# Eight-layer attention and expert kernel: finer hand-over at the dense expert blocks and the attention openings

### What is the reference?

```python
# g1 (g3 is alike, with biases): attention with a leaky relu
Wh = h @ W
e = leaky_relu((Wh @ a1)[:, None] + (Wh @ a2)[None, :], 0.2)
e = where(adj > 0, e, NEG);  out = softmax(e, axis=-1) @ Wh
# g2: the same without the leaky relu
# f1: dense mixture of 8 experts, hidden 256, the 2 best count
gate_scores = x @ Wg + bg
_, idx = top_k(gate_scores, 2);  mask = one_hot(idx, 8).sum(axis=-2)
h = gelu(einsum('td,edh->teh', x, W1) + b1);  y = einsum('teh,ehd->ted', h, W2) + b2
out = einsum('ted,te->td', y, mask)
# f3: dense mixture of 8 experts, hidden 128, the 2 best weighted by their softmax;
#     the normed tokens themselves are added too
# f2: 64 experts, computed sparsely (tokens are sent to rows by expert)
# every layer: x = x + layer(layernorm(x))
```

### What does the change do?

In f1 and f3 the gate logits go to one bank of accumulators (bank 6). The products `hidden` and `outputs` of the first round start right after the logits; the transposes of the combine weights and the bias products are placed between the steps of the first round (at steps 1 and 4, and 2 and 5), in banks 6 and 7, and the bias is added to the residual by chunk between the experts' adds. In f3 the add of the normed tokens moves ahead of the logits.

In g1 and g3 the exponentials of the per-tile factors come before those of the row factors; the relu and the weights of key tile 0 are made in four quarters; only the values of tiles 0 and 1 are made before them, the other 14 after; the projections of a chunk follow its copy, and reciprocals and residual adds follow chunk by chunk.

In g2 the values and their three slices are made in four groups of four tiles, with the first two roundings to bf16 on ScalarE, and the first column block of the attention waits for one group at a time.

```diff
@@ -73,7 +73,14 @@
     for stage, n in dict(veps=NQ, rstd=NQ, lg_ps=NQ, xnt=NQ, acc=NC).items():
         counts[stage]["f2"] = n
     counts["acct"]["g2"] = NQ
+    counts["xv"] = {"g1": 4, "g2": 2 * T // VG, "g3": 4}
+    for stage in ("rel", "q"):
+        counts[stage] = {p: T + NC - 1 for p in ("g1", "g3")}
+    for stage in ("high", "rest", "mid"):
+        counts[stage] = {p: T // VG for p in ("g0", "g2")}
     del counts["iota"]["f2"]
+    for p in EXPERTS:
+        counts["acc"][p] = NC
     for stage, n in dict(gap=1, gap_exp=1).items():
         counts[stage] = {p: n for p in ("f2", "f3")}
     for stage, n in dict(w0=24, w1=24, y_ps=NC, y=NC).items():
@@ -427,7 +434,7 @@
                     sp.wait_ge(*at("f2.out_ps", s + 1))
                     weights(e, b)
 
-                sp.wait_ge(*at("g2.xs", PARTS))
+                sp.wait_ge(*at("g2.xs", T // VG))
                 for b in range(9):
                     weights(b, b)
                 sp.wait_ge(*at("x_done", 5))
@@ -537,7 +544,7 @@
                                         pattern=[[1, P]], channel_multiplier=-1).then_inc(S("f2.consts"), 1)
 
             def sparse_consts():
-                pool.wait_ge(*at("g2.xv", 2))
+                pool.wait_ge(*at("g2.xv", 2 * T // VG))
                 link(nc.gpsimd.memset(ONES64[0:E2, :], 1.0))
                 nc.gpsimd.affine_select(out=TRI[0:E2, :], in_=ONES64[0:E2, 0:E2], compare_op=ALU.is_ge, fill=0.0, base=0,
                                         pattern=[[1, E2]], channel_multiplier=-1).then_inc(S("f2.consts"), 1)
@@ -765,26 +772,33 @@
                 if g != 2:
                     for c in range(NC):
                         mm(PS[:, c, :], WA1B[:, 0, :], XNT[:, c * CH:(c + 1) * CH], start=True, stop=True).then_inc(S(f"{ph}.abc_ps"), 1)
-                    pe.wait_ge(*at(f"{ph}.gbc", NC))
                     pe.wait_ge(*at(f"{ph}.xv", 2))
                     for j in range(T):
-                        pe.wait_ge(*at(f"{ph}.q", j + 1))
+                        if j:
+                            pe.wait_ge(*at(f"{ph}.q", j + NC))
+                        if j == 1:
+                            pe.wait_ge(*at(f"{ph}.xv", 4))
                         for c in range(NC):
+                            if j == 0:
+                                pe.wait_ge(*at(f"{ph}.gbc", c + 1))
+                                pe.wait_ge(*at(f"{ph}.q", c + 1))
                             last = mm(PS[:, c, :], XV[:, j, :], QT[:, j % 2, c * CH:(c + 1) * CH], start=(j == 0), stop=(j == T - 1))
                         last.then_inc(S(f"{ph}.q_used"), 1)
                 else:
                     return
                 pe.wait_ge(*at(f"{ph}.wx", 2))
-                pe.wait_ge(*at(f"{ph}.acct", NC))
                 for t in range(T):
-                    mm(PS[:, (4 + t // 3) % 8, (t % 3) * 129:(t % 3 + 1) * 129], ACCT[:, t * P:(t + 1) * P], W["wx"], start=True, stop=True).then_inc(S(f"{ph}.out_ps"), 1)
+                    if t % TPC == 0:
+                        pe.wait_ge(*at(f"{ph}.acct", t // TPC + 1))
+                    mm(PS[:, (4 + t // 2) % 8, (t % 2) * 129:(t % 2 + 1) * 129], ACCT[:, t * P:(t + 1) * P], W["wx"], start=True, stop=True).then_inc(S(f"{ph}.out_ps"), 1)
 
             def attend(c, first, last):
                 lo, hi = (P * t for t in CUTS[c])
                 if first == 0:
-                    pe.wait_ge(*at("g2.xs", PARTS))
                     wait(pe, "g2.acct", c - 1)
                 for j in range(first, last):
+                    if c == 0 and j % VG == 0:
+                        pe.wait_ge(*at("g2.xs", j // VG + 1))
                     for s in range(PARTS):
                         done = mm(PS[:, c % 2, 0:hi - lo], XS[:, j, s, :], MASK[:, j, lo:hi],
                                   start=(j == 0 and s == 0), stop=(j == T - 1 and s == PARTS - 1))
@@ -923,17 +937,20 @@
                 pe.wait_ge(*at(f"{ph}.xnt", NC))
                 pe.wait_ge(*at(f"w_{ph}", 16 * (3 if M["has_bg"] else 2)))
                 for t in range(T):
-                    bank, col = 4 + t * E // CH, t * E % CH
-                    last = mm(PS[:, bank, col:col + E], XNT[:, t * P:(t + 1) * P], M["wg"], start=True, stop=True)
+                    last = mm(PS[:, 6, t * E:(t + 1) * E], XNT[:, t * P:(t + 1) * P], M["wg"], start=True, stop=True)
                 last.then_inc(S(f"{ph}.lg_ps"), 1)
-                pe.wait_ge(*at(f"{ph}.cmb", 1))
-                for t in range(T):
-                    nc.tensor.transpose(PS[0:E, t // TPC, (t % TPC) * P:(t % TPC + 1) * P], M["cmb"][:, t, :], IDENT[:]).then_inc(S(f"{ph}.cmbt_ps"), 1)
-                pe.wait_ge(*at(f"{ph}.cmbt", NC))
-                for t in range(T):
-                    last = mm(PS[:, 4 + t // TPC, (t % TPC) * P:(t % TPC + 1) * P], M["cmbt"][0:E, t * P:(t + 1) * P], M["b2"][0:E, :], start=True, stop=True)
-                    last.then_inc(S(f"{ph}.bias_ps"), 1)
-                pe.wait_ge(*at(f"{ph}.acc", 1))
+
+                def turn_gates(c):
+                    pe.wait_ge(*at(f"{ph}.cmb", 1))
+                    wait(pe, f"{ph}.acc", c - 1)
+                    for i in range(TPC):
+                        nc.tensor.transpose(PS[0:E, 6 + c % 2, i * P:(i + 1) * P], M["cmb"][:, c * TPC + i, :], IDENT[:]).then_inc(S(f"{ph}.cmbt_ps"), 1)
+
+                def biases(c):
+                    pe.wait_ge(*at(f"{ph}.cmbt", c + 1))
+                    for i in range(TPC):
+                        t = c * TPC + i
+                        mm(PS[:, 6 + c % 2, i * P:(i + 1) * P], M["cmbt"][0:E, t * P:(t + 1) * P], M["b2"][0:E, :], start=True, stop=True).then_inc(S(f"{ph}.bias_ps"), 1)
 
                 def hidden(q, s):
 
@@ -964,6 +981,12 @@
                         elif not end:
                             hidden(q + 1, 0)
                         outputs(q, s)
+                        if isinstance(q, int) and q == 0:
+                            for c in range(2 * (s // 4), 2 * (s // 4) + 2):
+                                if s in (1, 4):
+                                    turn_gates(c)
+                                if s in (2, 5):
+                                    biases(c)
                 hidden(0, 0)
                 pair(0)
                 if E // 2 > 2:
@@ -1114,20 +1137,46 @@
                 copy_xnt(ph)
                 if g != 2:
                     act.wait_ge(*at(f"{ph}.shift", 1))
-                    for c in range(NC):
-                        act.wait_ge(*at(f"{ph}.abc_ps", c + 1))
-                        A(GBC[:, c * CH:(c + 1) * CH], PS[:, c, :], ACT.Exp, bias=SMALL[:, 0:1], scale=REST).then_inc(S(f"{ph}.gbc"), 1)
                     A(AU[:, :, 0], AB[:, :, 1], ACT.Exp, bias=SMALL[:, 1:2], scale=REST).then_inc(S(f"{ph}.uv"), 1)
                     A(SMALL[:, 5:6], SMALL[:, 3:4], ACT.Exp).then_inc(S(f"{ph}.uv"), 1)
                     A(AV[:, :, 0], AB[:, :, 1], ACT.Exp, bias=SMALL[:, 2:3], scale=SLOPE).then_inc(S(f"{ph}.uv"), 1)
+
+                    def factors(c):
+                        act.wait_ge(*at(f"{ph}.abc_ps", c + 1))
+                        A(GBC[:, c * CH:(c + 1) * CH], PS[:, c, :], ACT.Exp, bias=SMALL[:, 0:1], scale=REST).then_inc(S(f"{ph}.gbc"), 1)
+
+                    factors(0)
                     act.wait_ge(*at(f"{ph}.negc", 1))
-                    act.wait_ge(*at(f"{ph}.gbc", NC))
-                    for j in range(T):
-                        wait(act, f"{ph}.q", j - 1)
+                    for c in range(NC):
+                        if c + 1 < NC:
+                            factors(c + 1)
+                        act.wait_ge(*at(f"{ph}.gbc", c + 1))
+                        A(REL[:, 0, c * CH:(c + 1) * CH], GBC[:, c * CH:(c + 1) * CH], ACT.Relu, bias=SMALL[:, 6:7], scale=AU[:, 0, 0:1]).then_inc(S(f"{ph}.rel"), 1)
+                    for j in range(1, T):
+                        wait(act, f"{ph}.q", j - 1 + NC - 1 if j > 1 else 0)
                         A(REL[:, j % 2, :], GBC, ACT.Relu, bias=SMALL[:, 6:7], scale=AU[:, j, 0:1]).then_inc(S(f"{ph}.rel"), 1)
                 else:
                     act.wait_ge(*at(f"{ph}.shift", 1))
                     A(AV[:, :, 0], AB[:, :, 1], ACT.Exp, bias=SMALL[:, 2:3], scale=1.0).then_inc(S(f"{ph}.uv"), 3)
+
+                    def high(v):
+                        own = slice(v * VG, (v + 1) * VG)
+                        act.wait_ge(*at("g2.xv", 2 * v + 2))
+                        nc.scalar.copy(XS[:, own, 0, :], XV[:, own]).then_inc(S("g2.high"), 1)
+
+                    def middle(v):
+                        own = slice(v * VG, (v + 1) * VG)
+                        act.wait_ge(*at("g2.rest", v + 1))
+                        nc.scalar.copy(XS[:, own, 1, :], XV[:, own]).then_inc(S("g2.mid"), 1)
+
+                    high(0)
+                    high(1)
+                    middle(0)
+                    high(2)
+                    middle(1)
+                    high(3)
+                    middle(2)
```

(99 more changed lines are left out.)

### Where does the old version spend its time?

How to read it: one execution, slowest core, us unless ns; L and a number is a source line. 1 busy time by engine, 2 the same in 40 slices (tenths; PEclk the granted TensorE clock), 3 DMA queues, 4 the chain that set the end, 5 groups by cost and what they waited for, 6 DMA issues and landing times.

```text
span 1021.7 us, 16004 instructions
## 1 busy us (share of the span) xinstructions
PE 810.8 (79%) x4933; PEld 596.3 (58%) x4933; DVE 610.1 (60%) x1813; ACT 415.0 (41%) x722; POOL 192.4 (19%) x296
## 2 busy tenths in 40 slices
PE   4789988757996799579999659649888547984897
PEld 3346676645996344557777525549877433443675
DVE  6986699994885474533333446655444375646465
ACT  1545578843663554024334101116544206621342
POOL 2000000002441000100000104747777510001000
PEclk9999999998997799659999679959999858995799
DMA  7779999649995000000000020239988310000001
GB/s 249 313 251 324 363 354 315 201 133 346 363 353 191 1 0 1 21 1 18 14 21 11 4 93 22 74 107 275 294 259 235 102 36 0 1 0 12 5 20 49
DMA packets 88704, 138.69 MB, mean 136 GB/s; under 512 B 11985, under 2 KB 35647, under 8 KB 86592
## 3 DMA queue, kind: packets, MB, share of 16 engines
q1 hardware_dynamic: 84032, 133.44, 40.8%
q0 software_dynamic: 4096, 4.25, 1.3%
q10 hardware_dynamic: 512, 0.20, 0.1%
HBM read 64.87 MB, written 77.15 MB: 139 GB/s over the span
## 4 chain that ended last, share of the span: by engine, by line
PE 61%; DVE 19%; DMA 6%; issue 5%; ACT 4%; POOL 3%; SPq 1%; ACTq 0%; DVEq 0%; POOLq 0%
PE ps L773 11%; PE ps L947 8%; PE ps L956 8%; PE ps L721 5%; PE ps L662 4%; PE ps L789 3%; PE ps L676 3%; PE ps L892 3%; DVE arena L1425 3%; PE ps L900 3%; DMA y_by_token<-arena,x_normed 3%; PE ps L624 2%; PE ps L763 2%; DMA arena<-in_f_wr 2%; DVE ln_stats L1240 2%
## 5 line engine op out<-in xcount | busy, mean ns | idle before, releaser
L1779 DVE SCALAR_TENSOR_TENSOR x_residual<-ps,arena,x_residual 128x128 f32<-128x128 f32 x256 | 72.0, 344 | 103.3 <-PE ps L956 103.3
L773 PE MATMUL ps<-arena 128*128 128x512 f32 x256 | 116.2, 618 | 12.1 <-DVE arena L1553 12.1
L676 PE MATMUL ps<-arena 128*128 128x198 bf16 (+1 forms) x1024 | 103.8, 253 | 23.7 <-DVE arena L1427 8.8
L1052 ACT ACTIVATE x_normed<-arena 128x1024 bf16<-128x1024 f32 x96 | 104.9, 1141 | 32.0 <-DVE arena L1425 30.6
L956 PEld LDWEIGHTS ps<-arena 128*128 128x128 f32 x768 | 95.9, 192 | 30.3 <-issue 29.6
L1154 ACT ACTIVATE arena<-ps,arena 128x512 f32<-128x512 f32 x96 | 66.0, 687 | 113.6 <-PE ps L947 112.9
L676 PEld LDWEIGHTS ps<-arena 128*128 128x128 bf16 x1024 | 87.0, 99 | 42.2 <-issue 22.2
L576 POOL DMA_INDIRECT y_by_token<-arena,x_normed x96 | 94.4, 983 | 37.8 <-issue 21.2
L513 POOL TENSOR_TENSOR ln_rstd<-ln_var_eps,minus_half 128x8 f32<-128x8 f32 x14 | 25.2, 1802 | 394.8 <-DVE ln_var_eps L1245 394.8
L947 PE MATMUL ps<-x_normed_t,arena 128*128 128x512 f32 x192 | 96.5, 615 | 1.6 <-DVE x_residual L1764 1.6
L1553 DVE SCALAR_TENSOR_TENSOR arena<-arena,small,mask_t 128x2048 f32<-128x2048 f32 x32 | 75.1, 2351 | 37.3 <-PE ps L773 37.3
(11 more groups left out here) (294 smaller groups left out, 1248.9 us busy)
## 6 DMA issues: line engine op xcount, KB each, us to landing
x_by_expert<-blank_rows SPq DMA_DIRECT2D x32, 2064.0 KB, 22.9
arena<-in_f_w SPq DMA_DIRECT2D x96, 257.0 KB
arena<-in_adjt SPq DMA_DIRECT2D x8, 1024.0 KB, 7.6
arena<-x_by_expert SPq DMA_DIRECT2D x96, 64.5 KB
mask_t<-in_adjt SPq DMA_DIRECT2D x6, 1024.0 KB, 6.9
arena<-in_f_wr SPq DMA_DIRECT2D x1, 4112.0 KB, 19.0
arena<-in_f_wr SPq DMA_DIRECT2D x2, 1028.0 KB, 6.5
x_normed<-in_adjt SPq DMA_DIRECT2D x2, 1024.0 KB, 6.4
```

The costliest lines, as they stand in the source:

```text
L676: last = mm(PS[:, 4 * half + i // 2, (i % 2) * 198:(i % 2 + 1) * 198], M1[:, j % M1R, i * P:(i + 1) * P], VH[:, j, h, :, :] if isinstance( ...
L773: last = mm(PS[:, c, :], XV[:, j, :], QT[:, j % 2, c * CH:(c + 1) * CH], start=(j == 0), stop=(j == T - 1))
L1052: A(REACH[:, f % 4, :], ABC[:, h, ib * HB:(ib + 1) * HB], ACT.Relu, bias=NB[:, j, h:h + 1], scale=-BIG).then_inc(S("g0.reach"), 1)
L1779: last = V.scalar_tensor_tensor(X[:, tt, :], PS[:, 4 + s % 2, t * P:(t + 1) * P], M["cmb"][:, tt, bass.ds(2 * q + b, 1)], X[:, tt, :], ALU ...
```

### How fast was the old version?

| what | value |
|---|---|
| time, median of 3 | 1020.7 us (1019.93 to 1021.8) |
| time of the profiled execution | 1023.43 us |
| span in its profile | 1021.7 us |
| TensorE (PE) busy | 810.8 us, 79% of the span |
| VectorE (DVE) busy | 610.1 us, 60% |
| ScalarE (ACT) busy | 415.0 us, 41% |
| chain that ended last, by engine | PE 61%, DVE 19%, DMA 6%, issue 5%, ACT 4%, POOL 3% |
| L773 PE, attention products, x256 | 116.2 us busy |
| L1553 DVE, a tile's weights (128x2048), x32 | 2351 ns each |
| L1127 ACT, a tile's relu (128x2048), x32 | 2092 ns each |
| L513 POOL, part of the layer norm | 25.2 us busy |

### What did the forecast say?

The prediction took TensorE to set the end, idle at each hand-over behind a whole pass of another engine. Attentions g1 and g3 13, f1 8.5, f3 5.5 and g2 7 sum to 34 us: 987 us, range 977 to 1000.

### Faster or slower?

Run time went down by 3.8%.

The changed kernel takes 981.4 us (median of 4, 979.65 to 982.64) against 1020.32 us of the kernel before on the same chip: ratio 0.9619, 95% interval 0.9595 to 0.9642. That is 38.9 us less. The profiled execution took 982.64 us, its span is 980.8 us.

The account below looks back on a forecast made before the run.

Parts of the forecast that it names:

- Dense block f1: In f1, first steps fill 5.1 us of ranking idle; turning and biases lose 1.4 us of waits: 8.5 us less.
- Dense block f3: In f3, ScalarE's exponential and table load let only two hidden steps fit into the ranking: 5.5 us less.
- Tail of g1 and g3: After the products, TensorE's 5.46 us of projections stay, with a quarter of copies and adds: 4.7 us less each.
- Opening of g1 and g3: Key tile 0 is done early in quarters, but TensorE then waits for tile 1: 1.5 to 2 us gained each.
- g2, forecast 7 us: In g2, the first group of four tiles needs about 4 us, then VectorE stays ahead of TensorE: 7 us less.
- the named risk: The sparse block, paced by transfers, might absorb g2's 7 us, making the gain smaller.
- The way to a slower kernel that was named: Wait before key tile 1 lowers TensorE's clock; a third of 116 us doubled gives 1025 us; slower: 0.03.

### Why was the prediction right, and where its terms were off?

**Main cause.** The kernel became 38.9 us faster (1020.32 to 981.4 us, ratio 0.9619, 0.9595 to 0.9642) because TensorE, which paces the stretches concerned, no longer waits at their hand-overs for whole passes of other engines: its idle time fell from 210.9 to 180.3 us, by 30.6 of the 40.9 us between the two profiled executions. The other 10.3 us are the same products in less time, at a higher clock (mean granted clock 0.885 before, 0.906 after). That less idle time raises the clock is shown for the turning of the combine weights and the bias products of the dense blocks; in the other stretches it is likely, and part of the 10.3 us is scatter. Taking parts back in the changed kernel shows where it lies: the dense blocks' order is worth 13.7 us, the projections by chunk 10.6, g2's groups 5.8 (differences of the ratios, each uncertain by some 3.5 to 4.5 us). The quarters at the openings of g1 and g3 could not be seen in the total; with them taken back the trace shows 3.0 and 1.4 us.

**Direction and mechanism: right.** The forecast was 987 us, range 977 to 1000, from 34 us of gain, nearly all of it removed waits. All five stretches gained, each at least what was forecast. What it had too small were the clock's share in f1 and at the openings of g1 and g3, and in the tails it named the wrong engine as the bound.

**Dense block f1, forecast 8.5 us, trace 10.7: mis-sized.** The step put 5.1 us of filled idle time, 1.4 us of waits and only some 2 us for a warmer clock. Turning and bias products took 10.8 us at a granted clock of 0.50 before, and 6.2 us (2.1 and 4.1) at 1.00 after: 4.6 us, not 2. (Of 5.1 + 1.4 + 4.6 = 11.1 us, the first hidden products, 5.97 us instead of 5.51, take some back.) That this is the clock and not the new place of the products is shown in the kernel before, with these products in their old place: three throwaway products in f1's ranking time and four in f3's cut turning and biases from 10.8 to 6.4 us and from 8.3 to 5.7, and the whole kernel by 0.6% (ratio 0.994, 0.992 to 0.996). The Trainium skill's page "TensorE: Matmul & The Clock Gate", in "What's actually happening", has the engine's clock at one of two levels, set by how busy the engine has lately been; by that rule, the traces agree (0.50 and 1.00 in the stretches above).

With both dense blocks put back alone the kernel took 996.2 us (ratio 0.9753), 13.7 us more than changed; 14 us were forecast for the two.

**Dense block f3, forecast 5.5 us, trace 5.6: the number is right, in part by luck.** The forecast had ScalarE pass the gates' exponential and a table load before its first gelu, so that only two hidden steps fit into the ranking, and so it was: TensorE's idle time during the ranking went from 6.9 to 3.0 us. Turning and biases fell from 8.3 to 6.2 us, and 1.5 us of waits ahead of the biases and of the first expert went, but the experts' products took 70.9 us and not 68.4, as the first of them now run during the ranking and right behind it (granted clock 0.50 over the ranking, 0.92 over the 29 us behind it). The forecast had neither clock term, 2.1 us gained and 2.5 lost; they nearly cancel. The page "ScalarE: Activation LUTs" of the Trainium skill, in "What ACT_TABLE_LOAD costs", gives about 1283 ns for the load itself; the trace agrees with 1.28 us (from 908.76).

**Tail of g1 and g3, forecast 4.7 us each, trace 5.3: the bound was named wrongly.** It was said that TensorE's 5.46 us of projections stay. They fell to 3.8 us, with 0.8 us of waiting ahead of them and not 2.2 (behind 2.2 us they took 5.46 us in five of six cases and 3.82 in one), and they no longer bound the tail: VectorE's four groups of reciprocal and adds do, with 1.25 us each, 5.0 us in all behind the first chunk. The forecast's own terms, 5.46 us with a quarter of the copies (2.06) and of the adds (4.24), make 7.0 us, so 5.3 us less and not the 4.7 that it wrote; that 7.05 us was measured, with another engine as the bound, is luck. With the tails alone put in series again the tail of g1 was back at 12.3 us and the kernel took 992.02 us (0.9723), 10.6 us more.

**Opening of g1 and g3, forecast 1.5 to 2 us each: in the traces mis-sized, in the total not seen.** The new wait before key tile 1 came as forecast (2.92 us, key tile 1 at 348.44 us). The products ended 3.0 us earlier in g1 and 2.2 us in g3 than in the trace before. The forecast priced key tile 0 at the mean of 3.6 us; before, it stood behind 6.04 us of idle time, at a granted clock of 0.56 in g1, and took about 6.4 us (an estimate: 58.22 us less the 51.78 us that the other 15 take at the full clock). It now comes early and at 1.00, and key tiles 1 to 15 take 53.48 us. But with the opening alone put back the kernel took 982.47 us (0.9616, 0.9581 to 0.9652), by the ratio no more than with the whole change (0.9619): what the opening carries is smaller than the some 4 us that these runs can resolve.

**g2, forecast 7 us, trace 8.9.** The first masked product starts 8.5 us earlier behind the norm. 2.0 us of that are the score products ahead of the change (7.00 us before, 4.99 after), whose clock level changes between traces of equal code; with the whole change kept and only throwaway products added they took 7.00 us as well. The remaining 6.5 us are the groups': from the values' start to the first masked product it is 4.6 us and not 10.9, where about 4 had been forecast. With the groups alone taken back the kernel took 988.88 us (0.9676), 5.8 us more. Routing and the sparse block handed all of it on: 227.7 us before and 227.3 after from the first masked product to the next norm. So the named risk, that transfers might absorb it, did not come.

**The way to a slower kernel that was named** was that the wait before key tile 1 lowers the clock for a third of the product streams. The clock did fall: the granted clock was 0.83 and 0.82 over the next 10 us, and key tiles 1 to 15 took 53.48 us. With the gap filled by throwaway products it was 1.00 and they took 51.78 us, in both attentions; without them that happened in one attention of eight. The price was 1.7 us an attention, not the 20 us each that would have been needed.

**What stays open.** The parts taken back one by one sum to 30 us by the ratios and 34 us by the medians, not 38.9. The uncertainties of the five ratios make some 10 us for that sum, so the missing 9 us are not clear of noise; whether the parts help one another these runs don't tell. Single traces scatter by up to some 2.5 us a stretch, as the clock's level changes. What sets the level in a given execution was not found.

### What carries over to other kernels?

Read a hand-over twice: once for the idle time that a finer grain takes away, and once for the clock of the products behind it, which here was worth up to a third as much again (10.3 us beside 30.6, at least 2 of them scatter). Filling an idle stretch of TensorE with work that is needed anyway can pay both; when a chunked tail is planned, ask which engine bounds it once the chunks overlap, as it may be another than before. A new wait of 3 us in the middle of a stream was cheap here, some 1.7 us of slower products, but not free.

### What did the runs show of the hardware?

- Throwaway products made a kernel faster: 3 in f1's and 4 in f3's idle time took 6 us off 1020 us (ratio 0.994, 0.992 to 0.996).
- The low clock came back behind short products with small gaps: over the turning and bias products of f1 (6.4 us busy of 8.0) in the kernel before with throwaway products the granted clock was 0.85, and over the 5.9 us of hidden products behind them 0.62.
- The level is not the same from execution to execution in equal code: the 32 logit products of f1 took 7.0 us in six of eight traces, 5.4 and 4.7 in the other two; a bias stretch took 7.2 or 5.0 us behind the same 5.1 us of idle time. The product stream behind a wait of 2.92 us took 53.48 us in seven of eight attentions and 51.78 in the eighth. Gains under some 2.5 us read from single traces at such places need this in mind.
